# Mixture-of-experts stage: small copies on ScalarE instead of VectorE, one-hot block with the token tiles innermost

**Profiler page.** How to read it: one execution, slowest core, us unless ns; L and a number is a source line. 1 busy time by engine, 2 the same in 40 slices (tenths; PEclk the granted TensorE clock), 3 DMA queues, 4 the chain that set the end, 5 groups by cost and what they waited for, 6 DMA issues and landing times. The chain is left out here.

```text
span 690.4 us, 13549 instructions
## 1 busy us (share of the span) xinstructions
PE 597.0 (86%) x4640; PEld 511.2 (74%) x4640; DVE 469.9 (68%) x856; ACT 327.3 (47%) x795; POOL 379.4 (55%) x231
## 2 busy tenths in 40 slices
PE   4999879999999999998898778888978888888891
PEld 4888547777777757787776368888978888888790
DVE  2354457777777748777766647778878888888660
ACT  4664334544454446732221044546745555555540
POOL 3555224444443513332221348888888898888863
PEclk9999989999999999999999988989989999999996
DMA  7349000000000000050000315555655556565221
GB/s 260 129 148 344 9 0 1 2 1 0 0 0 0 0 1 1 24 127 21 19 19 19 132 31 149 153 154 150 158 155 153 154 153 155 154 156 156 31 19 14
DMA packets 47712, 57.90 MB, mean 84 GB/s; under 512 B 31415, under 2 KB 40063, under 8 KB 45631
## 3 DMA queue, kind: packets, MB, share of 16 engines
q1 hardware_dynamic: 13375, 49.48, 21.3%
q0 software_dynamic: 34304, 7.99, 8.6%
HBM read 50.14 MB, written 7.06 MB: 83 GB/s over the span
## 5 line engine op out<-in xcount | busy, mean ns | idle before, releaser
L1500 POOL DMA_INDIRECT y_out<-f_y,f_ids_out x48 | 121.4, 2530 | 25.1 <-issue 15.5
L1488 POOL DMA_INDIRECT f_got<-table,f_ids x48 | 77.9, 1623 | 45.7 <-issue 36.9
L1284 PE MATMUL psum<-f_x_hi,gu_hi 128*128 128x260 f32 x192 | 62.7, 326 | 31.8 <-DVE f_hid L1448 24.9
L343 POOL TENSOR_TENSOR b_kblk<-b_kT,s_headmask 96x1536 f32<-96x1536 f32 x15 | 41.7, 2780 | 86.9 <-ACT b_kT L516 86.9
L1433 DVE TENSOR_TENSOR gu_lo<-gu_raw,gu_hi 128x768 fp32r<-128x768 f32 x60 | 70.9, 1201 | 3.8 <-ACT gu_hi L1343 3.2
L1309 PE MATMUL psum<-d_hi,f_hid_hi 128*87 128x192 f32 (+1 forms) x288 | 73.3, 254 | 0.0
L1309 PE MATMUL psum<-d_lo,f_hid_hi 128*87 128x192 f32 (+1 forms) x288 | 72.4, 252 | 0.0
L1309 PE MATMUL psum<-d_hi,f_hid_lo 128*87 128x192 f32 (+1 forms) x288 | 72.4, 251 | 0.0
L1284 PEld LDWEIGHTS psum<-f_x_hi,gu_hi 128*128 128x128 f32 x192 | 40.8, 213 | 35.2 <-DVE f_hid L1448 27.3
L1448 DVE TENSOR_TENSOR f_hid<-f_gate,psum 128x260 f32<-128x260 f32 x96 | 39.8, 423 | 35.1 <-PE psum L1284 20.1
L1364 ACT ACTIVATE f_gate<-psum 128x260 f32<-128x260 f32 x96 | 36.7, 382 | 48.8 <-PE psum L1284 48.1
(11 more groups left out here) (181 smaller groups left out, 1721.5 us busy)
## 6 DMA issues: line engine op xcount, KB each, us to landing
gu_raw<-expert_gu_in SPq DMA_DIRECT2D x16, 1536.0 KB, 8.7
d_raw<-expert_d_in SPq DMA_DIRECT2D x16, 576.0 KB, 4.5
a_raw<-patches_in SPq DMA_DIRECT2D x16, 512.0 KB, 4.4
table<-rows SPq DMA_DIRECT2D x1, 2210.0 KB
y_out<-d_base SPq DMA_DIRECT2D x20, 78.0 KB
a_tok_w<-tok_w_in SPq DMA_DIRECT2D x1, 768.0 KB, 4.6
f_got<-table,f_ids POOLq DMA_INDIRECT x48, 5.4
y_out<-f_y,f_ids_out POOLq DMA_INDIRECT x48, 6.6
```

Source lines behind the costliest of these rows:

```text
L343: eng.tensor_tensor(kblk[par][:, m, :, 0:HH * PATCHES].rearrange("p b (h k) -> p b h k", h=HH), kT[:, m, :, 1:SEQ].unsqueeze(2).broadcast_ ...
L1284: last = nc.tensor.matmul(b, wt, xt, start=(i == 0), stop=(i == len(passes) - 1), skip_group_check=True)
L1488: nc.gpsimd.indirect_dma_start(out=got[p][0:n, b, :], out_offset=None, in_=table, in_offset=bass.IndirectOffsetOnAxis(ap=ids[p][0:n, b:b + ...
L1500: nc.gpsimd.indirect_dma_start(out=out, out_offset=bass.IndirectOffsetOnAxis(ap=ids_out[p][0:n, b:b + 1], axis=0), in_=y[p][0:n, b, :], in ...
```

**Starting point.**

- median of 3: 687.28 us (684.9 to 690.64)
- the profiled execution: 692.23 us, span 690.4 us
- mean granted clock of TensorE, as a share of full speed: 0.946
- busy over the span: PE, DVE, ACT, POOL: 86%, 68%, 47%, 55%
- busy in 560 to 650 us (90 us): PE, DVE, ACT, POOL: 74.10, 75.57, 50.26, 81.00 us

**Computes.**

```python
def _L0_ffn_ref(hidden_states, gate_weight, Wg, Wu, Wd, Ws_g, Ws_u, Ws_d):
    x = hidden_states.reshape(n, d)                      # 2080 x 192
    scores = jax.nn.sigmoid(x @ gate_weight.T)           # 16 experts
    capacity = math.ceil(n / E * TOP_K)                  # 260
    topk_score, topk_ids = jax.lax.top_k(scores.T, capacity)
    xg = x[topk_ids]
    gate = jax.nn.silu(jnp.einsum('ecd,efd->ecf', xg, Wg))
    up = jnp.einsum('ecd,efd->ecf', xg, Wu)
    out = jnp.einsum('ecf,edf->ecd', gate * up, Wd)
    out = out * topk_score[..., None]
    y = jnp.zeros((n, d), x.dtype).at[topk_ids.reshape(-1)].add(out.reshape(-1, d))
    ...
h = _L0_tok_ref(x, L0_tok_w, L0_tok_b)
h = jnp.concatenate([cls_tok ..., h], axis=1)
h = h + _L0_attn_ref(_layernorm(h, axis=-1), ...)
h = h + _L0_ffn_ref(_layernorm(h, axis=-1), ...)
```

**Change tried.** In the expert stage three things move or turn. The copy of the token numbers per slot block (`slotid`), the copy of the gathered list (`ids_out`) and the copies of the scores (`score`) are made by ScalarE, in its own order, and no longer by VectorE. The one-hot block has the 20 token tiles innermost instead of the 87 slots, and is compared with a constant `iota` that holds the slot numbers repeated 20 times (so that constant is 104x1740 instead of 104x87); TensorE reads the block with a step of 20 elements. The scores are copied in one instruction over all 87 rows, for which GpSimd clears the third block of `got` once ahead of the first gather. GpSimd keeps the lo half of the down weights as before.

```diff
--- before.py
+++ after.py
@@ -1188,7 +1188,7 @@
         s = Sems(nc, ctx, "f")
         bank, ident = t["bank"], t["ident"]
         raw, hi, lo = ([(t[f"gu_{kind}{q}"], t[f"d_{kind}{q}"]) for q in range(2)] for kind in ("raw", "hi", "lo"))
-        hot = [sb(f"hot{p}", [TT, TILES, SLOTP], FP16) for p in range(2)]
+        hot = [sb(f"hot{p}", [TT, SLOTP, TILES], FP16) for p in range(2)]
         slotid = [sb(f"slotid{p}", [TT, TILES, 3], FP16) for p in range(2)]
         ids = [sb(f"ids{p}", [SLOTP, 3], U32) for p in range(2)]
         ids_out = [sb(f"ids_out{p}", [SLOTP, 3], U32) for p in range(2)]
@@ -1246,10 +1246,11 @@
             def list_tokens(e, p):
 
                 pe.wait_ge(s("hot_ready"), e + 1)
+                pe.wait_ge(s("slotid_ready"), e + 1)
                 if not least(e, 1):
                     pe.wait_ge(s("ids_ready"), e)
                 for i in range(TILES):
-                    last = nc.tensor.matmul(ids_b, hot[p][:, i, :], slotid[p][:, i, :], start=(i == 0),
+                    last = nc.tensor.matmul(ids_b, hot[p][:, :, i], slotid[p][:, i, :], start=(i == 0),
                                             stop=(i == TILES - 1), skip_group_check=True)
                 last.then_inc(s("listed"), 1)
 
@@ -1355,6 +1356,22 @@
                         act.wait_ge(s("up_done"), FET * e)
                     nc.scalar.activation(dst[:, :], x_b[k], ACT.Identity).then_inc(s("x_rounded"), 1)
 
+            def keep_slotid(e, p):
+                if not least(e, 2):
+                    act.wait_ge(s("listed"), e - 1)
+                nc.scalar.activation(slotid[p][:, :, :], t["slotid"][:, bass.ds(e, 1)].rearrange("p o i b -> p (o i) b"),
+                                     ACT.Identity).then_inc(s("slotid_ready"), 1)
+
+            def keep_score(e, p):
+
+                act.wait_ge(s(f"got{p}"), 24 * (e - p) + 48)
+                if not least(e, 2):
+                    act.wait_ge(s("y_ready"), 3 * e - 3)
+                    act.wait_ge(s(f"added{p}"), 24 * (e - p))
+                nc.scalar.activation(ids_out[p][:, :], ids[p][:, :], ACT.Identity)
+                nc.scalar.activation(score[p][:, :], got[p][:, :, bass.ds(e + TURN, 1)].rearrange("p b o -> p (b o)"),
+                                     ACT.Identity).then_inc(s("score_kept"), 1)
+
             def body(e, p, after):
                 for f in range(FET):
                     n = e * FET + f
@@ -1373,6 +1390,8 @@
                     round_rows(e + 1)
                     for j in (4, 5):
                         round_weights(e + 1, 1 - p, j)
+                if after == 3:
+                    keep_slotid(e + 3, 1 - p)
 
                 if not least(e, 2):
                     act.wait_ge(s(f"added{p}"), 24 * (e - p))
@@ -1384,7 +1403,12 @@
                     n = THIRDS[b]
                     nc.scalar.activation(y[p][0:n, b, :], down_b[b][0:n, :], ACT.Identity,
                                          scale=score[p][0:n, b:b + 1]).then_inc(s("y_ready"), 1)
-
+                if after:
+                    keep_score(e + 1, 1 - p)
+
+            for e in range(3):
+                keep_slotid(e, e % 2)
+            keep_score(0, 0)
             round_rows(0)
             round_weights(1, 1, 0)
             experts(act, body)
@@ -1394,10 +1418,8 @@
             def one_hot(e, p):
                 if not least(e, 2):
                     dve.wait_ge(s("listed"), e - 1)
-                nc.vector.tensor_copy(slotid[p][:, :, :], t["slotid"][:, bass.ds(e, 1)].rearrange("p o i b -> p (o i) b"))
                 col = t["slotp"][:, bass.ds(e * TILES, TILES)]
-                nc.vector.tensor_tensor(hot[p][:, :, :], t["iota"].unsqueeze(1).broadcast_to([TT, TILES, SLOTP]),
-                                        col.unsqueeze(2).broadcast_to([TT, TILES, SLOTP]),
+                nc.vector.tensor_tensor(hot[p][:, :, :], t["iota"], col.unsqueeze(1).broadcast_to([TT, SLOTP, TILES]),
                                         ALU.is_equal).then_inc(s("hot_ready"), 1)
 
             def token_ids(e, p):
@@ -1405,18 +1427,6 @@
                 if not least(e, 2):
                     dve.wait_ge(s(f"got{p}"), 24 * (e - p))
                 nc.vector.tensor_scalar(ids[p][:, :], ids_b, float(IDMID), None, ALU.add).then_inc(s("ids_ready"), 1)
-
-            def keep_score(e, p):
-
-                dve.wait_ge(s(f"got{p}"), 24 * (e - p) + 48)
-                if not least(e, 2):
-                    dve.wait_ge(s("y_ready"), 3 * e - 3)
-                    dve.wait_ge(s(f"added{p}"), 24 * (e - p))
-                nc.vector.tensor_copy(ids_out[p][:, :], ids[p][:, :])
-                nc.vector.tensor_copy(score[p][:, 0:2],
-                                      got[p][:, 0:2, bass.ds(e + TURN, 1)].rearrange("p b o -> p (b o)"))
-                nc.vector.tensor_copy(score[p][0:THIRDS[2], 2:3],
-                                      got[p][0:THIRDS[2], 2, bass.ds(e + TURN, 1)]).then_inc(s("score_kept"), 1)
 
             def split_rows(e):
 
@@ -1460,8 +1470,6 @@
                         split_weights(e + 1, 1 - p, j)
                 if after == 3:
                     one_hot(e + 3, 1 - p)
-                if after:
-                    keep_score(e + 1, 1 - p)
                 if after >= 2:
                     split_weights(e + 2, p, 0)
 
@@ -1470,7 +1478,6 @@
             one_hot(1, 1)
             token_ids(1, 1)
             one_hot(2, 0)
-            keep_score(0, 0)
             split_rows(0)
             split_weights(1, 1, 0)
             experts(dve, body)
@@ -1515,6 +1522,10 @@
                     split_down(e + 1, 1 - p)
                 add(e, p)
 
+            for g in got:
+                last = nc.gpsimd.memset(g[:, 2, :], 0.0)
+            last.then_inc(s("got_clear"), 1)
+            pool.wait_ge(s("got_clear"), 1)
             gather(0, 0)
             gather(1, 1)
             experts(pool, body)
@@ -1620,7 +1631,7 @@
         "clsmask": np.concatenate([np.eye(32, HEADS, dtype=np.float32)] * 3)[:CROWS],
         "ones": np.ones((128, 128), np.float16),
         "before": -(tt[:, None] >= tt[None, :]).astype(np.float16),
-        "iota": np.tile(np.arange(SLOTP, dtype=np.float16), (TT, 1)),
+        "iota": np.tile(np.arange(SLOTP, dtype=np.float16)[:, None], (TT, 1, TILES)),
         "ids": (np.arange(TILES)[None, :] * TT + tt[:, None] - IDMID).astype(np.float16),
         "restart": restart.reshape(TT, -1),
         "bitf": np.tile(np.array(bits[:-1], np.float32), (TT, 1)),
```

**Predicted.** GpSimd was taken as the wall: period from 17.8 to about 16.3 us, 21 us over 14 experts, plus 2 us at the start, less under 1 us for the larger constant; 687.3 - 22 = 665 us, between 654 and 677.

**Outcome.** Change in run time: +4.1%.

The changed kernel takes 715.4 us (median of 4, 713.59 to 720.5) against 686.1 us in the same comparison: ratio 1.0414, 95% interval 1.0365 to 1.0464. It is slower by 4%, where 665 us was forecast. The profiled execution has a span of 714.0 us (before: 690.4) and a mean granted clock of 0.923 (before: 0.946).

The account below looks back on a forecast made before the run.

Parts of the forecast that it names:

- A small copy on VectorE waits for GpSimd, and TensorE behind it: Expert stage: VectorE's token-number copy lasts 3.09 us waiting for GpSimd's subtractions; TensorE idles 24.9 us in 14 experts behind it.
- GpSimd is the wall, at 16.3 us per expert: Expert stage: once TensorE stops waiting, GpSimd's work and fixed gaps set the period, falling from 17.8 to about 16.3 us.
- GpSimd's gathers get shorter as the compare gets faster: Expert stage: compare in about half of 1.96 us, the stretch of the gather beside it mostly gone, 0.7 us per expert.
- Its two terms, 0.7 and 0.5 us: GpSimd's savings per expert: 0.7 us from the gather's stretch, another 0.5 from idle that isn't a fixed gap and shorter scatters.
- the 0.4 us of idle time: GpSimd's idle per expert that isn't a fixed gap, about 0.4 us, named with shorter scatters as giving another 0.5.
- The 2 us at the start: Start of the kernel, three compares in a row ahead of the first gathers: the change gives 2 us there.
- the strongest way to the other side: Expert stage: 40-byte-step loads cost TensorE 2.4 us more per expert and ScalarE holds it: about 700 us; slower 0.03.
- The other half of that way: ScalarE waits in order for the scatter to land ahead of its next gate and holds TensorE as VectorE did.

**Why the prediction was wrong.**

**The main cause.** One wait of VectorE for GpSimd went away and another took its place, ahead of each expert; and the token list takes longer. The forecast was 22 us less; the kernel took 715.4 us against 686.1, 29 us more (ratio 1.041). The wait for the copy is gone, but two costs eat up more than it gave, and four kernels separate them, all with the copies on ScalarE:

| | GpSimd subtracts, as in the change | GpSimd clears a spare tile instead |
|---|---|---|
| list loads of 250 ns (tiles innermost) | 715.4 us, 1.041 | 688.9 us, 0.997 |
| list loads of 125 ns (slots innermost) | 705.9 us, 1.025 | 677.2 us, 0.981 |

The larger one is the meeting of VectorE's weight splits with GpSimd's subtraction ahead of each expert: the splits wait, and TensorE waits for them, up to 2.1 us each time in the changed kernel. With GpSimd's instruction replaced by one that reads no SBUF, 4.4% of the time goes, at either length of the loads. The smaller one is the list: turned with the token tiles innermost, the one-hot block is loaded by TensorE with a step of 40 bytes, each of the 20 loads per expert takes 250 ns instead of 125, and the list takes 2.98 us of TensorE's chain instead of 0.81, 30 us over 14 experts. Undoing that is worth 1.7%, as a part of it lies where TensorE would stand idle (37.3 us of idle time with the short loads, 22.2 with the long ones). Either half of the change brings the meeting by itself: with the layout alone, the copies left on VectorE, the kernel took 716.1 us and TensorE waited 16.0 us for the splits, the same as in the whole change; with the copies alone it took 705.9 us.

**Step by step.**

- *A small copy on VectorE waits for GpSimd, and TensorE behind it.* Right for the kernel before: the copy lasted up to 3.9 us, against 0.15 undisturbed, and takes 0.19 us on ScalarE. The Trainium skill, page "SBUF — State Buffer", section "Who interferes with whom", says that a VectorE copy in a two-port mode and GpSimd exclude each other. The copy's wait until GpSimd was done agrees with it; that this copy ran in such a mode, no row shows.
- *With the copy gone TensorE's idle time goes, and GpSimd is the wall, at 16.3 us per expert.* This step failed. With the copies moved and the layout left alone the kernel took 705.9 us, ratio 1.025. Before, GpSimd ran behind: its subtraction of the down weights began at 577.78 us, 4.8 us after ScalarE had rounded them, and met only the small copy. In the changed kernel it began 0.08 us after the rounding (570.65 to 570.73 us), and there it meets VectorE's weight splits: two of them take 4.98 us instead of 1.9. TensorE's idle time in the expert stage (from 400 us to 30 us before the end) fell only from 35.8 to 22.2 us, and what is left stands ahead of each expert; one expert takes 19.2 us (from the list at 557.58 us to the second after it, at 595.93) instead of 17.8, and GpSimd has time to spare. That the two instructions meet by their reads was tested: with a clearing in place of the subtraction the splits went from 1.6 us to 0.98 and idle from 22.2 to 0.9 us. By the Trainium skill, page "SBUF — State Buffer", section "Who interferes with whom", a VectorE instruction with two SBUF inputs contends with a GpSimd instruction that reads SBUF, not with one that only writes; these runs agree.
- *GpSimd's gathers get shorter as the compare gets faster.* The size came, the way to it did not. The compare went from 1.96 to 1.05 us and the gathers from 1.63 to 1.39 us in the mean, 0.7 us per expert as forecast. But with the copies alone, where the compare took 3.20 us, the gathers took 1.40 us as well: so it was not the faster compare. In both kernels the gathers ran ahead of the compare (in the changed one until 570.71 us, the compare from 575.15) and no longer beside it (before, a gather from 592.60, the compare from 592.01). Nothing came of it, as GpSimd had time to spare in the changed kernel.
- *The sum itself.* Its two terms, 0.7 and 0.5 us, add up to 1.2 us per expert (1.6 if the 0.4 us of idle time stands beside the 0.5), and not to the 1.5 between 17.8 and 16.3; that is 4 us of the forecast at most. The 2 us at the start came, near enough: the first three gathers ended at 395.4 us, before at 397.1.
- *The list's loads.* The sum had zero for them, and this is the second step that failed. They stood in the prediction as the strongest way to the other side, with 0.12 us more per load and 700 us, in a forecast that gave a slower kernel 3%; the load took 0.125 us more. The size was right and the chance wrong. The other half of that way, that ScalarE would wait in its order for a scatter and hold TensorE, did not come in the changed kernel: it waited 0.5 us for scatters, once. The clock was not in the 700 us.
- *Why a step of 40 bytes is slow.* With a step of 8 bytes the shortest load took 157 ns, against 117 for adjacent elements and 228 for 40 bytes. The Trainium skill, page "SBUF — State Buffer", section "Door 1: The DMA port swizzle", says that SBUF is read in lines of 16 bytes, that two accesses to a line are needed for full bandwidth, and that each access in a new line pays. The order of the three agrees, but the step of 8 bytes, still two elements to a line, was not free here.
- *The clock.* Not in the sum. The loss to the lower clock went from 22.6 to 39.3 us. Two things come ahead of a fall here, and in the changed kernel they stand side by side: idle time and the row of list matmuls. The long row is not needed: with the copies alone, where the list is short again and 37.3 us are idle, 35.8 us were lost. The idle time is not needed either: with GpSimd clearing instead of subtracting, TensorE was idle for 0.9 us in 257, and the clock fell behind each of 14 rows of 20 matmuls with 3 columns, 27.4 us lost in that stretch. Nor does the row always do it: with the row three blocks of matmuls later it fell behind 10 of 14. It hardly fell (8.5 us) where the 20 stood in groups of five between the gate matmuls and TensorE was seldom idle (7.8 us). At half clock gate and up matmuls follow each other at 0.22 us instead of 0.12.

**What stays open.** The clearing takes 1.07 us and the subtraction 1.43 at the median, so the 4.4% hold a shorter GpSimd too. The kernel before was not run with the clearing, so how much the same meeting costs there isn't known. With the long loads kept but the list in four groups of five behind the first four blocks, the kernel took 682.7 us (0.994); with the list in one row behind the fourth block, 701.9 us (1.017). How much of the gain of the groups is the clock and how much the later list isn't split cleanly, as the one late row also moved TensorE's waits into the gate. And even without the meeting, moving the copies alone gave 677.2 us and not 665: ScalarE then waited 32.4 us, in its order, for scatters to land ahead of the next gate. Why the slower TensorE sets the small copy on VectorE free is argued from the timelines; that it is set free is measured (median 154 ns with the layout alone, 770 before).

**What to carry to other kernels.**

Price a layout on its reader's side first: here an operand that a slack engine writes twice as fast and the busiest engine loads at half speed was a loss, and the reader's instruction count (20 loads per expert) is the multiplier. When one wait that held several engines in step is taken away, ask what will run side by side next; here the idle time went from one place of the chain to another, where two engines now started together. A row of tiny matmuls can cost behind it as well as in itself (27.4 us of lost clock in a stretch with 14 rows of 2.98 us); look at the granted clock after it, and try it in small groups between large ones.

**What the runs showed of the hardware.**

- The weight load of 87 columns of 16-bit elements: 117 ns at least with adjacent elements, 157 with a step of 8 bytes, 228 with 40 (medians 125, 179, 250). With a step of 40 bytes the 20 loads and matmuls took 2.98 us at full clock and 2.99 at half.
- The granted clock fell to half behind 20 matmuls of 3 columns with no idle window of TensorE ahead of it, and stayed there for some 3 us (GpSimd clearing, long loads); in the changed kernel, with idle time ahead, for 3 or for 6.
- A VectorE subtraction of two SBUF tiles, 0.95 us alone, took up to 4.13 us in the changed kernel, beside the end of a GpSimd gather and two subtractions that followed without a gap; beside a GpSimd instruction that only writes, it took 0.98.
- The compare of 1740 16-bit elements went from 1.96 to 1.05 us once all operands had adjacent elements innermost, with one of them broadcast over an outer dimension.
